# Last phase of a convolution, attention and FFN chain: variance from fp32 squares, one fused clip and addition, another place for the variance

## The diff under test

ScalarE's squares are written once, in fp32, and go straight into four fp32 matmuls in place of eight bf16 ones; the second square (g_hi) and GpSimd's subtraction (g_lo) are gone. These matmuls now stand at the head of TensorE's slot, and the step that takes the variance from PSUM stands early in VectorE's. The lower clip and the addition of the stream become one VectorE operation; GpSimd no longer adds.

```diff
 # GpSimd
-                    n = s - P3
-                    if has(n):
-                        pool.wait_ge(xf_in[n % FR], 16 * (n // FR + 1))
-                        wait(pool, s_cut2, n + 1)
-                        tt(o[:, n % OR, :], o[:, n % OR, :], xf[:, n % FR, :], ALU.add).then_inc(s_fin, 1)
...
-                    n = s
-                    if has(n):
-                        wait(pool, n_hi, n + 1)
-                        wait(pool, n_var, n - 1)
-                        tt(lo[n % 2][:, :], sq[n % 2][:, :], hi[n % 2][:, :], ALU.subtract).then_inc(n_lo, 1)
 # ScalarE
-                        wait(act, n_lo, n - 1)
+                        wait(act, n_var, n - 1)
                         ac(sq[n % 2][:, :], x4[:, n % XR, :], ACT.Square, scale=C ** -0.5).then_inc(n_sq, 1)
-                        wait(act, n_var, n - 1)
-                        ac(hi[n % 2][:, :], x4[:, n % XR, :], ACT.Square, scale=C ** -0.5).then_inc(n_hi, 1)
 # VectorE
                     largest(s - 1, 2)
+                    n = s - 1
+                    if has(n):
+                        wait(dve, n_var, n + 1)
+                        wait(dve, n_pw, n - 1)
+                        ts(var[n % 2][:, :], sm_ps[0:CH, 0:NCH], 0.0, EPS_LN, ALU.max, ALU.add).then_inc(n_cp, 1)
                     n = s - P3
...
-                        ts(o[:, n % OR, :], o[:, n % OR, :], scale2[g % 2][:, 0:1], QCLIP, ALU.mult, ALU.min).then_inc(s_cut1, 1)
+                        ts(o[:, n % OR, :], o[:, n % OR, :], scale2[g % 2][:, 0:1], QCLIP, ALU.mult, ALU.min).then_inc(s_cut, 1)
...
-                        wait(dve, s_cut1, n + 1)
-                        ts(o[:, n % OR, :], o[:, n % OR, :], -QCLIP, None, ALU.max).then_inc(s_cut2, 1)
-                    n = s - 1
-                    if has(n):
-                        wait(dve, n_var, n + 1)
-                        wait(dve, n_pw, n - 1)
-                        ts(var[n % 2][:, :], sm_ps[0:CH, 0:NCH], 0.0, EPS_LN, ALU.max, ALU.add).then_inc(n_cp, 1)
+                        wait(dve, s_cut, n + 1)
+                        dve.wait_ge(xf_in[n % FR], 16 * (n // FR + 1))
+                        stt(o[:, n % OR, :], o[:, n % OR, :], -QCLIP, xf[:, n % FR, :], ALU.max, ALU.add).then_inc(s_fin, 1)
 # TensorE, ahead of the first product of the slot
+                    n = s - 1
+                    if has(n):
+                        wait(pe, n_sq, n + 1)
+                        wait(pe, n_cp, n)
+                        for _, _, i in scaling(s - 1):
+                            pe.wait_ge(gam_s, 3 * i + 1)
+                        for j in range(NCH):
+                            last = mm(sm_ps[0:CH, j:j + 1], sq[n % 2][:, chunk(j)], const("spread"), start=True, stop=True)
+                        last.then_inc(n_var, 1)
 # TensorE, between the second product and the repeated first one
-                    n = s - 1
-                    if has(n):
-                        wait(pe, n_lo, n + 1)
...
-                        for j in range(NCH):
-                            mm(sm_ps[0:CH, j:j + 1], hi[n % 2][:, chunk(j)], spread16, start=True, stop=False)
-                            last = mm(sm_ps[0:CH, j:j + 1], lo[n % 2][:, chunk(j)], spread16, start=False, stop=True)
-                        last.then_inc(n_var, 1)
```

More of the change, by code:

```diff
@@ L1273, in phase3 @@
     x4_d, od, w1, w2, b2, BR = v["x4_d"], v["od"], v["w1"], v["w2"], v["b2"], v["BR"]
-    spread16 = v["spread16"][:, :]
     K1 = CM + BR
@@ L1286, in phase3 @@
         sq = [sb(ctx, f"g_sq{i}", [CM, T]) for i in range(2)]
-        hi = [sb(ctx, f"g_hi{i}", [CM, T], BF16) for i in range(2)]
-        lo = [sb(ctx, f"g_lo{i}", [CM, T], BF16) for i in range(2)]
         var = [sb(ctx, f"g_var{i}", [CH, NCH]) for i in range(2)]
@@ L1313, in phase3 @@
         ones_set = sem(ctx, "g_ones")
-        n_sq, n_hi, n_lo, n_var, n_cp, n_pw, n_bc, n_y = (
-            sem(ctx, f"gn_{n}") for n in ("sq", "hi", "lo", "var", "cp", "pw", "bc", "y"))
+        n_sq, n_var, n_cp, n_pw, n_bc, n_y = (sem(ctx, f"gn_{n}") for n in ("sq", "var", "cp", "pw", "bc", "y"))
         s_yhi, s_ylo, s_pre, s_top1 = (sem(ctx, f"g_{n}") for n in ("s_yhi", "s_ylo", "s_pre", "s_top1"))
@@ L1318, in phase3 @@
             sem(ctx, f"g_{n}") for n in ("s_hid", "s_h", "s_hhi", "s_hlo", "s_out", "s_o", "s_top2"))
-        s_cut1, s_cut2, s_fin = (sem(ctx, f"g_{n}") for n in ("s_cut1", "s_cut2", "s_fin"))
+        s_cut, s_fin = (sem(ctx, f"g_{n}") for n in ("s_cut", "s_fin"))
         gam, gam_row, gam_top, gam_col, gam_s = (sem(ctx, f"gam_{n}") for n in ("part", "row", "top", "col", "scale"))
@@ L1530, in _ @@
                         last.then_inc(s_out, 1)
-                    n = s - 1
-                    if has(n):
-                        wait(pe, n_lo, n + 1)
-                        wait(pe, n_cp, n)
-                        for _, _, i in scaling(s - 1):
-                            pe.wait_ge(gam_s, 3 * i + 1)
-                        for j in range(NCH):
-                            mm(sm_ps[0:CH, j:j + 1], hi[n % 2][:, chunk(j)], spread16, start=True, stop=False)
-                            last = mm(sm_ps[0:CH, j:j + 1], lo[n % 2][:, chunk(j)], spread16, start=False, stop=True)
-                        last.then_inc(n_var, 1)
                     n = s - P2
```

## What the kernel has to compute

```python
def _ln_t(v, eps=1e-05):
    m = jnp.mean(v, axis=-1, keepdims=True)
    s = jnp.var(v, axis=-1, keepdims=True)
    return (v - m) / jnp.sqrt(s + eps)

def _quantize_activations_groupwise(x):      # 5 groups along the batch
    ...
        gamma = jnp.max(jnp.abs(ag))
        xq = xq.at[g * gs:(g + 1) * gs].set(jnp.clip(ag * QB / (gamma + EPS), -QB + EPS, QB - EPS))

def _bitlinear(x, W, b):
    Wb = _binarize_weights_groupwise(W)
    y = jnp.einsum('btc,oc->bto', x, Wb) + b
    return _quantize_activations_groupwise(y)

h = _bitlinear(x, W1, b1)                    # 96 -> 384
h = jax.nn.gelu(h, approximate=False)
out = _bitlinear(h, W2, b2)                  # 384 -> 96
...
t = t + _L1_ffn_ref(_ln_t(t), ...)
```

## Where the time went without the edit

| what | value |
|---|---|
| median time of 3 runs | 2685.36 us (2684.94 to 2685.48) |
| profiled execution: own time, span | 2677.81 us, 2676.0 us |
| whole span, busy: TensorE / VectorE / ScalarE / GpSimd | 82% / 63% / 52% / 51% |
| 2300 to 2400 us (all parts running), busy: PE / DVE / ACT / POOL | 68.19 / 92.65 / 69.36 / 78.16 us, granted clock 0.95 |
| 2640 us, last tiles | one tile each 1.6 us |
| mean of one, VectorE: reduction of g_o, g_var, lower clip of g_o | 0.606, 0.156, 0.546 us |
| mean of one, VectorE: g_h_lo, g_y | 1.658, 0.615 us |
| mean of one, ScalarE: g_sq, g_hi | 0.563, 0.562 us |
| mean of one, GpSimd: g_root, g_lo | 1.252, 1.063 us |

### One profiled run, no edit

How to read it: one execution, slowest core, us unless ns; L and a number is a source line. 1 busy time by engine, 2 the same in 40 slices (tenths; PEclk the granted TensorE clock), 3 DMA queues, 4 the chain that set the end, 5 groups by cost and what they waited for, 6 DMA issues and landing times. The chain is left out here.

```text
span 2676.0 us, 37265 instructions
## 1 busy us (share of the span) xinstructions
PE 2190.2 (82%) x12204; PEld 1370.7 (51%) x12204; DVE 1686.1 (63%) x2774; ACT 1386.6 (52%) x1755; POOL 1364.0 (51%) x1140
## 2 busy tenths in 40 slices
PE   3567764489999999999999999998698876677772
PEld 1222221356666766666666676655355544444431
DVE  3569664245555665556655556543257889988888
ACT  0121220146666666666666666654238866666672
POOL 0122322145555555555555555543578877777745
PEclk9988887589999999999999999998559989988896
DMA  2265434101221122211122211100211122222125
GB/s 73 61 146 120 108 74 100 30 1 37 53 53 33 35 53 51 53 50 35 35 53 53 50 35 35 33 16 19 76 43 35 37 74 70 79 71 78 55 83 145
DMA packets 60496, 156.52 MB, mean 58 GB/s; under 512 B 12309, under 2 KB 53850, under 8 KB 53978
## 3 DMA queue, kind: packets, MB, share of 16 engines
q1 hardware_dynamic: 60314, 154.21, 22.1%
HBM read 96.98 MB, written 57.19 MB: 58 GB/s over the span
## 5 line engine op out<-in xcount | busy, mean ns | idle before, releaser
L864 POOL TENSOR_TENSOR root<-var,consts 112x4 f32<-112x4 f32 x112 | 114.1, 1018 | 380.7 <-DVE var L1032 380.7
L1188 PE MATMUL hid_ps<-mid_y,up 98*128 98x448 f32 x672 | 284.0, 559 | 9.0 <-DVE mid_y L1014 6.2
L1249 PE MATMUL yz_ps<-h,down 128*97 128x448 f32 x672 | 274.3, 544 | 1.0 <-DVE x L1038 0.9
L1381 POOL TENSOR_TENSOR g_o<-g_o,g_xf 96x448 f32<-96x448 f32 x105 | 183.5, 1747 | 162.2 <-DVE g_o L1481 162.2
L1506 PE MATMUL g_pre_ps<-g_y_hi,w 100*128 100x448 f16 x315 | 133.0, 422 | 128.5 <-POOL g_y_lo L1386 124.8
L1475 DVE TENSOR_REDUCE g_top<-g_pre_ps 128x1 f32<-128x1344 f32 x105 | 163.5, 1557 | 88.8 <-PE g_pre_ps L1507 88.7
L868 POOL TENSOR_TENSOR lo<-sq,hi 97x448 bf16<-97x448 f32 x112 | 115.9, 1034 | 202.5 <-ACT hi L923 202.5
L928 ACT ACTIVATE sq<-x 97x448 f32<-97x448 f32 x112 | 64.6, 577 | 274.8 <-DVE x L1066 274.8
L912 ACT ACTIVATE h<-hid_ps 128x1344 f32<-128x1344 f32 x112 | 144.7, 1292 | 96.5 <-PE hid_ps L1188 95.6
L1091 PEld LDWEIGHTS x_ps<-consts,root 112*97 112x97 f32 x1344 | 167.7, 166 | 49.6 <-issue 45.1
L1091 PE MATMUL x_ps<-consts,root 112*97 112x112 f32 x1344 | 187.5, 262 | 3.5 <-POOL root L882 2.9
(11 more groups left out here) (250 smaller groups left out, 5842.6 us busy)
## 6 DMA issues: line engine op xcount, KB each, us to landing
p_x<-in_x SPq DMA_DIRECT2D x48, 392.0 KB, 11.8
xc<-conv_stream SPq DMA_DIRECT2D x16, 1176.0 KB
xin<-in_x SPq DMA_DIRECT2D x16, 1176.0 KB
ffn_stream<-x SPq DMA_DIRECT2D x105, 168.0 KB
g_x<-ffn_stream SPq DMA_DIRECT2D x105, 168.0 KB
g_xf<-ffn_stream SPq DMA_DIRECT2D x105, 168.0 KB, 2.6
out<-g_o SPq DMA_DIRECT2D x105, 168.0 KB, 2.5
conv_stream<-p_conv SPq DMA_DIRECT2D x32, 392.0 KB
```

What stands on the lines that cost most here:

```text
L1188: last = mm(hid_ps[:, m, 0:T], up[:, 128 * m:128 * m + 128], y2[0:CX, :], start=True, stop=True)
L1249: last = mm(y_ps[0:CM, 0:T], down[:, m, :], h[:, m, :], start=(m == 0), stop=(m == HB - 1))
L1381: tt(o[:, n % OR, :], o[:, n % OR, :], xf[:, n % FR, :], ALU.add).then_inc(s_fin, 1)
```

## On the chip

Run time went down by 4.8%.

The changed kernel takes 2557.3 us (median of 4 runs, 2555.6 to 2558.14), against 2685.15 us for the kernel before in the same comparison: a ratio of 0.9524, 95% interval 0.9508 to 0.9541.

A forecast was written before the change was run, and what follows sets the result against it. Full slots were bound by a loop through four engines, then by VectorE. Gains of about 50 us there, some 10 before, 8 after and 8 in the last slots were summed as 76 to 85, giving 2605 us, range 2570 to 2645.

The forecast's parts named there:

- The loop, and VectorE as the bound behind it: Full slots: a loop through four engines holds 6.3 to 6.6 us; once opened, VectorE bounds the slot.
- The full slot: All parts running: from 6.7 us to 5.7 to 5.8 a slot, some 55 slots, about 50 us gained.
- the prediction's window: Full slots before the change: 100 us holding 15 finished tiles, from which 6.7 us a slot was taken.
- The upper clip: VectorE: falls from 1.17 us to about 0.4, with 2.8 us of GpSimd work gone and the variance early.
- The other stages: Outside the full slots: some 10 us before them, 8 after, 8 more in the last 21, nothing for the first.
- The slots before the clips begin: 25 slots with second product, no clips: lose 0.56 us of ScalarE work and a GpSimd operation each, some 10 us.
- the drain: The 25 slots after the full ones: lose up to 0.4 us each, 8 us.
- the last tiles: Last 21 slots: GpSimd's addition and VectorE's clip, 1.6 us a slot, become about 1.1, 8 us gained.
- The first slots: Start of the last phase: nothing counted.
- The fp32 matmuls: TensorE, variance: four may cost a few tenths more than eight bf16 ones, but on an engine with slack.
- the prediction's strongest opposite case: TensorE: fp32 matmuls and new order keep its lower clock, 8 us a slot, about 2745 us; chance of slower 0.03.

## Review

### Why the prediction had the direction and the mechanism right, and the size too small

**Main cause.** In the slots in which all parts of the phase run, the time was set by a dependency loop: GpSimd's addition stood ahead of its g_y_lo, g_y_lo released TensorE's first product, the product VectorE's reduction, and the clip behind the reduction released the addition again. With nothing changed but GpSimd's order (g_y_lo first, then the addition), so that no work was saved, the kernel took 2610.8 us instead of 2678.3, 48 full slots 280.7 us instead of 338.8, and the product's wait for g_y_lo in them fell from 95.1 us to 2.0. The whole change took these slots to 258.5. Moving the lower clip and the addition into one VectorE operation alone gave 2584.6 us.

**The loop, and VectorE as the bound behind it: right.** The prediction named this loop, and said that VectorE sets the slot once it is open. An undisturbed slot of 6.79 us before is one turn of it, start to start: addition 2.35, g_y_lo 1.08, product 1.36, reduction 1.48, lower clip 0.52. The prediction took phase means instead, 1.75 for the addition and 1.37 for g_y_lo; in these slots the addition is longer and g_y_lo shorter. One VectorE operation more in the changed kernel raised the median full slot from 4.96 to 5.38 us and the time to 2591.1 us, while GpSimd's busy time in these slots fell from 192.68 to 102.75 us.

**The full slot: the step that failed, mis-sized at both ends.** The prediction took 6.7 us before and 5.7 to 5.8 after, over 55 slots: about 50 us. Measured over 54 slots (48 of them 80.3 us, the next six 11.2), the gain is 91.5 us, and these 41 us are nearly all of what was missed, about half of them at each end. (The forecast's terms add up to 76 to 81 us, not to the 76 to 85 it gave; that is small beside this.) The windows view of the lower clip alone in the kernel before, for the 100 us ahead of the prediction's window and the 100 us behind it (length, busy us and count, clock, DMA share, GB/s):

```profile
2200.00:2300.00 100.00, 5.30 (x14) 0.91 0.25 74
```

```profile
2400.00:2500.00 100.00, 5.31 (x14) 0.88 0.24 71
```

- Before, the mean is 338.8 / 48 = 7.06 us. The 6.7 came from one window of 100 us with 15 finished tiles at a granted clock of 0.95; the windows of 100 us ahead of it and behind it finished 14 each, at 0.91 and 0.88. The undisturbed slot is 6.79 us, and slots of 8 to 9.3 us, in part of which TensorE ran at the lower of its two clock levels (1.2 GHz against 2.4), come often: 15 of 48 were over 7.5 us, all with a granted clock of 0.63 to 0.81, where the slots of 6.79 us had 1.00. After, 4 of 48 were over 7.5 us. The granted clock of the whole stretch rose from 0.91 to 0.95.
- After, an undisturbed slot is 4.96 us, and the mean with the disturbed ones is 258.5 / 48 = 5.39. The prediction added durations, 5.6 us, said that the starts overlap "a little", and then went up instead of down for the clock. The seven recorded durations sum to 5.52 us, but each instruction starts 0.07 to 0.08 us before the recorded end of the one before, 0.56 us a slot. The Trainium skill has a reason for it in "Perfetto Trace Analysis", section "Optimizing Scalar/DVE Operations": a profiled latency is longer than the time for which the engine is held, because the wait for the write's acknowledgement overlaps with the next instruction. The trace agrees on the overlap, 0.07 to 0.08 us; it does not show what fills it.

**The upper clip: the size right, one of its two reasons wrong.** It was forecast to fall from 1.17 us to about 0.4, since it had waited for GpSimd's operations, with less GpSimd work and the variance early; it fell to 0.44. The 1.17 was a mean over the whole phase; in the full slots it was 1.78. With the order changed alone, or the fusion alone, the clip still took 1.06 us and a slot 5.79 or 5.66. With the fp32 squares on top of the fusion, and the variance still late, it took 0.44, and the kernel gained 21.5 us more, so the early variance had no part in it. How much of the 21.5 us is the clip's, no run separates. The Trainium skill, "SBUF — State Buffer", section "Who interferes with whom", has VectorE in a two-port mode, or with two SBUF inputs while GpSimd's instruction reads SBUF, contend with GpSimd for one pair of ports, whoever issues first keeping it for the whole instruction. The traces agree that each engine can hold up the other: a clip of 2.13 us before, ending with g_root; an addition of 2.38 us before, beside VectorE's g_h_lo, where it takes 1.2 us at the end; and a g_root of 3.34 us after, across two VectorE operations with two SBUF inputs. They do not bear out the order by recorded starts: this g_root started 0.39 us ahead of the first of the two, which still took its usual 0.61 us.

**The other stages: right within a few us.** The slots before the clips begin gained 9.3 us (forecast about 10), the drain 10.2 (8), the last tiles 11.5 (8; 1.02 us a tile where 1.1 was forecast). The first slots, which were left at nothing, lost 3.8: the fp32 squares alone took them from 90.1 us to 96.1, and the fusion or the new order alone left them at 90.1.

**The fp32 matmuls: right that they cost a few tenths, wrong that they cost nothing.** From the first one to what follows, they take 0.72 us at the higher clock where the eight bf16 ones took 0.39. In the full slots, with VectorE as the bound, that does not show; in the first slots it does. Alone in the kernel before, with the loop closed, the fp32 squares made it slower, 2716.0 us against 2678.3 (ratio 1.0116), at a granted clock of 0.76 in the full slots. The lower clock that the prediction's strongest opposite case feared of the fp32 matmuls did therefore occur, but only without the fusion. What made the clock fall in that run is not settled.

**The early variance** is worth some 5 us: without the move the kernel took 2563.1 us against 2557.3 with it, and the intervals of the two ratios to the kernel before touch. Only 1.2 us of it lie in the 48 full slots.

### What to carry to other kernels

In a pipeline of engines that each work in a fixed order, look for an operation that nobody hurries for (a last addition) standing ahead of one that another engine waits for; swapping the two costs nothing and gave 67 us here. Once a loop is open, price the next bound by the distances between starts on the busiest engine, not by the sum of durations, and take the slot before from the whole stage, not from one window. Test a bound by adding work to it: one small operation more on VectorE told it apart from GpSimd, which the chain of waits had named.

### What the runs showed of the hardware that was not expected

- A busy time can be waiting. g_root, the same operation of the same size, took 1.15 us on average in the full slots before, 3.02 after, and 1.03 with the changed kernel's combined operation split in two; what differs is which VectorE operations it meets and when. Where it met g_h_lo it ended 0.87 us behind it, 3.34 us long in the changed kernel and 2.25 in the kernels with the fusion and the variance late.
- A VectorE clip that meets GpSimd can wait through two GpSimd operations that follow without a gap (1.03 and 1.20 us): it lasted 2.13 us. With GpSimd's order swapped it started 0.02 us after g_root and lasted 1.13 us, ending within 0.05 us of g_root although g_lo followed without a gap.
- The waiting can sit in a loop that sets the time: GpSimd's addition was 2.38 us of the 6.79 us of a slot, 1.2 us more than beside the last tiles. What the loop would take without that was not tried.
- Less work can go with a lower clock and a longer time: with four fp32 matmuls in place of eight bf16 ones for the variance and one GpSimd and one ScalarE operation less per slot, the granted clock fell from 0.91 to 0.76 and 48 full slots grew by 35 us; in the kernels where the loop was open, the clock in these slots was 0.95 to 0.99.
